# A fused attention and low-rank FFN layer: new projection order, attention output turned by TensorE, and an output projection that begins in the last head

**Profile.** How to read it: one execution, slowest core, us unless ns; L and a number is a source line. 1 busy time by engine, 2 the same in 40 slices (tenths; PEclk the granted TensorE clock), 3 DMA queues, 4 the chain that set the end, 5 groups by cost and what they waited for, 6 DMA issues and landing times.

```text
span 1655.8 us, 29031 instructions; the slowest of 8 cores (1638.9 to 1655.8 us)
## 1 busy us (share of the span) xinstructions
PE 1495.3 (90%) x10065; PEld 792.4 (48%) x10065; DVE 658.4 (40%) x1241; ACT 540.0 (33%) x931; POOL 236.8 (14%) x404
## 2 busy tenths in 40 slices
PE   4899999999988989989899898999968999999985
PEld 2444444444555555545555455555533444444442
DVE  6661222223433344333443334443412455445542
ACT  3541111100244444545445454555550110111110
POOL 0222443001110111102211122111120000000000
PEclk9999999999999999999999999999988999999996
DMA  9730222354920221111212012110097133334211
GB/s 240 233 52 11 39 38 37 78 105 77 150 39 11 36 42 33 25 28 36 43 33 40 13 36 43 36 30 13 18 167 196 27 127 111 105 104 128 102 52 76
DMA packets 92921, 116.37 MB, mean 70 GB/s; under 512 B 70640, under 2 KB 74864, under 8 KB 86128
## 3 DMA queue, kind: packets, MB, share of 16 engines
q1 hardware_dynamic: 80448, 75.58, 15.0%
q0 software_dynamic: 12336, 38.94, 14.9%
HBM read 115.70 MB, written 29.36 MB: 88 GB/s over the span
## 4 chain that ended last, share of the span: by engine, by line
PE 72%; DVE 9%; DMA 6%; DVEq 5%; issue 4%; ACT 3%; POOL 0%; SPq 0%; ACTq 0%; POOLq 0%
PE PS L503 20%; PE PS L679 14%; PE PS L603 8%; PE PS L701 5%; PE PS L723 5%; PE PS L703 5%; DMA AB<-kr_spill 3%; PE PS L645 3%; PE PS L614 3%; PE PS L673 3%; DMA attn_spill<-AB 2%; PE PS L668 2%; DVEq L966 2%; DVE AB L929 1%; PE PS L685 1%
## 5 line engine op out<-in xcount | busy, mean ns | idle before, releaser
L1093 ACT ACTIVATE AB<-PS,AF 128x512 bf16<-128x512 f32 (+3 forms) x640 | 394.9, 623 | 347.7 <-PE PS L703 328.8
L503 PE MATMUL PS<-AB 128*128 128x512 bf16 x1536 | 336.8, 382 | 5.2 <-ACT AB L988 5.2
L679 PE MATMUL PS<-AB 128*128 128x512 bf16 x1152 | 315.5, 382 | 4.9 <-DVE AB L913 4.5
L701 PE MATMUL PS<-AB 128*128 128x512 bf16 (+3 forms) x640 | 224.1, 350 | 26.3 <-ACT AB L1093 25.5
L603 PE MATMUL PS<-AB 128*128 128x512 bf16 x1024 | 232.9, 382 | 12.9 <-DMA AB<-attn_spill 12.9
L503 PEld LDWEIGHTS PS<-AB 128*128 128x128 bf16 x1536 | 150.7, 98 | 189.0 <-issue 12.5
L723 PE MATMUL PS<-AB 128*128 128x129 bf16 x2176 | 230.9, 221 | 4.5 <-POOL AB L451 4.3
L723 PEld LDWEIGHTS PS<-AB 128*128 128x128 bf16 x2176 | 168.1, 98 | 133.6 <-issue 23.4
L703 PE MATMUL PS<-AB 128*128 128x512 bf16 (+3 forms) x640 | 223.8, 350 | 0.0
L451 POOL TENSOR_TENSOR AB<-AB 128x128 bf16<-128x128 bf16 x256 | 117.8, 467 | 656.7 <-ACT AB L1093 655.5
L679 PEld LDWEIGHTS PS<-AB 128*128 128x128 bf16 x1152 | 111.7, 98 | 131.4 <-issue 11.4
(11 more groups left out here) (100 smaller groups left out, 1040.5 us busy)
## 6 DMA issues: line engine op xcount, KB each, us to landing
AB<-x SPq DMA_DIRECT2D x17, 1024.0 KB, 6.7
AF<-x SPq DMA_DIRECT2D x15, 1024.0 KB, 7.3
AB<-wab POOLq DMA_DIRECT2D x24, 512.0 KB, 7.0
out<-AB SPq DMA_DIRECT2D x9, 1024.0 KB, 4.3
AB<-ow POOLq DMA_DIRECT2D x16, 512.0 KB, 22.1
attn_spill<-AB SPq DMA_DIRECT2D x64, 128.0 KB, 2.0
out<-AF SPq DMA_DIRECT2D x7, 1024.0 KB, 4.4
AB<-qbn POOLq DMA_DIRECT2D x16, 384.0 KB, 6.9
```

What stands on the lines that cost most here:

```text
L503: m = e.matmul(PB(2 + u % NU), B(weight_at(n) + 128 * k, 128), B(O_LN1 + 2048 * k + 512 * g, 512), start=(k == 0), stop=(k == 15), skip_gr ...
L679: m = e.matmul(PB(bank), B(w + 128 * k, 128), B(O_QLAT + 2048 * k + 512 * part, 512), start=(k == 0), stop=(k == size - 1), skip_group_che ...
L701: e.matmul(PB(st % 2, o, w), B(A_KN + 2048 * b + 128 * j, 128), B(A_QN + 2048 * b + q0, w), start=True, stop=False, skip_group_check=True)
L1093: e.activation(B(A_P + 512 * (st % NP) + o, w), PB(st % 2, o, w), ACT.Exp, bias=F(F_NB + h % 2, 1), scale=SCALE).then_inc(S["exp_act"], 1)
```

**Timings so far.**

| what | value |
|---|---|
| time, median of 3 runs | 1659.09 us |
| profiled execution: its own time | 1658.0 us |
| its span, slowest core | 1655.8 us (others from 1638.9) |
| TensorE busy | 1495.3 us, 90% |
| VectorE busy | 658.4 us, 40% |
| ScalarE busy | 540.0 us, 33% |
| GpSimd busy | 236.8 us, 14% |

**Reference program.**

```python
# per core: x is [2048 tokens, 2048], 16 heads
h = layernorm(x)
q = rmsnorm(h @ q_a_w) @ q_b_w            # 1536 latent; 128 + 64 (rope) per head
kv_raw = h @ kv_a_w                       # 512 latent + 16 x 64 rope keys
kv = rmsnorm(kv_raw[:, :512]) @ kv_b_w    # per head 128 key + 128 value columns
p = softmax(causal(q k^T / sqrt(192)))
x2 = x + concat_heads(p @ v) @ o_w        # 2048 x 2048 projection
g = layernorm(x2)
sc = g @ Wr.T                             # 32 experts, the two best are kept
w = softmax(sc) * top2_mask(sc); w = w / (w.sum() + 1e-8)
hU = g @ U                                # 32 experts x rank 16 = 512
out = x2 + ((w * hU) @ V) * (0.9 + 0.2 * (w @ sigmoid(attr @ Wa)))
```

**Change tried.** The order of the projections of a head becomes kn, qr, first qn, nk, other qn, three v, nq, last v (before: kn, first qn, nk, other qn, qr, first v, nq, other v). Projection pieces end at step 36 of a head instead of 38. Each generation is transposed by TensorE three steps after it ended (four 128x128 transposes into its own PSUM banks), copied to SBUF by VectorE and stored to DRAM in the layout that the output projection wants, so the loads of the output stage are plain copies. In the last head, the loads of chunks 0 to 3 are issued after its first query group; 12 pieces of 4 matmuls of the output projection go into steps 28 to 39, five whole groups follow before the output stage, which makes two chunks (256 tokens). In the output stage 3.5 groups of the projection fall on a step (7 on two steps). The last three V products use four banks. The router of chunk c runs in step c+2, behind the first group's addition, instead of at the end of step c+1. The FFN weights are loaded in three parts in the last head, the four last blocks of output weights in one transfer, the ring of residual chunks has 7 places (5 before), and the last chunk is stored in four pieces.

```diff
-    order = kn + qn[:1] + nk + qn[1:] + qr + v[:1] + nq + v[1:]
+    order = kn + qr + qn[:1] + nk + qn[1:] + v[:3] + nq + v[3:]
...
-LAST_FILL = 38
+LAST_FILL = 36
+NAT, NX, EO, EO_STEP = 2, 7, 2, 28      # NAT was 3, NX was 5
...
+def ended(st):
+    h, n = divmod(st, NS)
+    qg, j, _ = STEPS[n]
+    return 4 * h + qg if j == 4 * qg + 3 else None
...
+def early_piece(n):
+    if n < EO_STEP:
+        return None
+    group, part = divmod(n - EO_STEP, 4)
+    return *divmod(group, 4), 4 * part, 4 * part + 4
+
+def o_done(i):
+    return min(4 * NTC, 4 * EO + 7 * i // 2)
+
+def o_bank(n):
+    return 6 + n % 2 if n < 4 * EO else n % 3
+
+def v_bank(c, g):
+    return g if c >= NTC - 3 else 3
...
 # sync: store of a generation, early loads, plain load of a chunk
+                    e.wait_ge(S["gt_ev"], n + 1)
+                    dst = attn_spill[4 * qg:4 * qg + 4, :, h, :].rearrange("c p t -> p c t")
...
+                    if n == 4 * (NH - 1):
+                        e.wait_ge(S["pj_ev"], G_BASE[NH])
...
+                        for c in range(3):
+                            sync_load_at(e, c)
+                            sync_load_x(e, c)
+                        sync_load_at(e, 3)
...
-            e.dma_start_transpose(dst, attn_spill[128 * c:128 * (c + 1), :]).then_inc(
+            e.dma_start(B(P_AT + 2048 * (c % NA), 2048),
+                        attn_spill[c].rearrange("p h t -> p (h t)")).then_inc(
                 S[f"at_in{c % NA}"], 16)
...
 # tensor: attention loop
+                    if h == NH - 1 and early_piece(n):
+                        pe_o(e, *early_piece(n))
+                    if ended(st - 3) is not None:
+                        pe_gen_t(e, ended(st - 3))
                     if st >= 1:
                         pe_pv(e, st - 1)
             pe_pv(e, NS * NH - 1)
-            e.wait_ge(S["wow"], 256)
-            e.wait_ge(S["at_ev"], 4 * NH)
+            for n in range((NS - EO_STEP) // 4, 4 * EO):
+                pe_o(e, *divmod(n, 4), 0, 16)
+                if n == (NS - EO_STEP) // 4:
+                    pe_gen_t(e, 4 * NH - 1)
+            e.wait_ge(S["gt_ev"], 4 * NH)
...
+        def pe_gen_t(e, gen):
+            e.wait_ge(S["at_ev"], gen + 1)
+            for i in range(4):
+                m = e.transpose(PBH(2 + 2 * (gen % 2), 128 * i, 128),
+                                B(A_AT + 512 * (gen % NAT) + 128 * i, 128), B(O_ID, 128))
+            m.then_inc(S["gt_pe"], 1)
...
 # tensor: scores of a head wait for kn, qn, qr instead of nq
-                e.wait_ge(S["pj_ev"], place(h, "nq") + 1)
+                e.wait_ge(S["pj_ev"], ready(h))
...
 # vector: output step
+            if i == NTC + 1:
+                dve_router(e, i - 2)
             for g in range(4):
...
+                if g == 1 and 2 <= i <= NTC:
+                    dve_router(e, i - 2)
+                if o_done(i) + g < o_done(i + 1):
+                    dve_x2(e, *divmod(o_done(i) + g, 4))
                 if i >= 3:
                     c = i - 3
                     e.wait_ge(S["out_pe"], 4 * c + g + 1)
-                    e.scalar_tensor_tensor(XR(c, g), PB(3), ST(S_F0 + c % 3), XR(c, g),
+                    e.scalar_tensor_tensor(XR(c, g), PB(v_bank(c, g)), ST(S_F0 + c % 3), XR(c, g),
                                            ALU.mult, ALU.add).then_inc(S["out_ev"], 1)
...
-            if 1 <= i <= NTC:
-                c = i - 1
-                scp = PB(7, 0, NE)
...
+        def dve_gen_t(e, gen):
+            e.wait_ge(S["gt_pe"], gen + 1)
+            if gen >= NAT:
+                e.wait_ge(S[f"at_st{gen % NAT}"], 16 * (gen // NAT))
+            e.tensor_copy(B(A_ATT + 512 * (gen % NAT), 512),
+                          PBH(2 + 2 * (gen % 2), 0, 512)).then_inc(S["gt_ev"], 1)
```

More of the change, by code:

```diff
@@ L56 @@
 NP = 6
-NAT = 3
+NAT = 2
+A_ATT = 87168
 P_UA = 41984
@@ L88 @@
 NF = 4592
-NX = 5
+NX = 7
+EO = 2
+EO_STEP = 28
 NA = 4
@@ L102 @@
         "set_rdy", "pj_pe", "pj_ev", "sq_rdy", "bp_rdy", "bl_act", "bs_act",
-        "bias_rdy", "s_pe", "exp_act", "mask_rdy", "pv_pe", "at_ev", "at_st0",
-        "at_st1", "at_st2", "o_pe", "x2_ev", "at_in0",
+        "bias_rdy", "s_pe", "exp_act", "mask_rdy", "pv_pe", "at_ev", "gt_pe",
+        "gt_ev", "at_st0", "at_st1", "o_pe", "x2_ev", "at_in0",
         "at_in1", "at_in2", "at_in3", "xr_in0", "xr_in1", "xr_in2", "xr_in3",
-        "xr_in4", "out_st0", "out_st1", "out_st2", "out_st3", "out_st4",
+        "xr_in4", "xr_in5", "xr_in6", "out_st0", "out_st1", "out_st2", "out_st3", "out_st4", "out_st5", "out_st6",
         "l2_var", "l2_log", "l2_rstd", "h2_rdy", "t2_pe", "t2_ev", "hu_pe",
@@ L214, with ready @@
 G_BASE = [sum(len(g) for g in GROUPS[:h]) for h in range(NH + 1)]
-LAST_FILL = 38
+LAST_FILL = 36
+def ended(st):
+    if not 0 <= st < NS * NH:
+        return None
+    h, n = divmod(st, NS)
+    qg, j, _ = STEPS[n]
+    return 4 * h + qg if j == 4 * qg + 3 else None
 def place(h, kind):
     return G_BASE[h] + max(n for n, g in enumerate(GROUPS[h]) if g[0] == kind)
+def ready(h):
+    return max(place(h, "qn"), place(h, "kn"), place(h, "qr") if h < NH - 1 else 0) + 1
 def fill_table(h):
@@ L281, in build @@
     kr_spill = nc.dram_tensor("kr_spill", [NH * DR, T], BF16, kind="Internal").ap()
-    attn_spill = nc.dram_tensor("attn_spill", [T, NH * DV], BF16, kind="Internal").ap()
+    attn_spill = nc.dram_tensor("attn_spill", [NTC, 128, NH, 128], BF16, kind="Internal").ap()
     ident_np = np.eye(128, dtype=ml_dtypes.bfloat16)
@@ L310, in build @@
         XRING = (F(F_XB, 2048), F(F_X2S, 2048), BF(89088, 2048), BF(A_QN, 2048),
-                 BF(A_QR, 2048))
+                 BF(A_QR, 2048), BF(74752, 2048), BF(78848, 2048))
         def XR(c, g):
@@ L354, in sync_program @@
                     n = 4 * h + qg
[L355 to L359, removed]
+                    e.wait_ge(S["gt_ev"], n + 1)
+                    dst = attn_spill[4 * qg:4 * qg + 4, :, h, :].rearrange("c p t -> p c t")
+                    e.dma_start(dst, B(A_ATT + 512 * (n % NAT), 512).rearrange(
+                        "p (c t) -> p c t", t=128)).then_inc(S[f"at_st{n % NAT}"], 16)
+                    if n == 4 * (NH - 1):
+                        e.wait_ge(S["pj_ev"], G_BASE[NH])
+                        for b in range(NAT):
+                            e.wait_ge(S[f"at_st{b}"], 16 * len(range(b, n + 1, NAT)))
+                        for c in range(3):
+                            sync_load_at(e, c)
+                            sync_load_x(e, c)
+                        sync_load_at(e, 3)
             for b in range(NAT):
                 e.wait_ge(S[f"at_st{b}"], 16 * len(range(b, 4 * NH, NAT)))
-            for c in range(NA):
-                sync_load_at(e, c)
+            for c in range(3, NX):
                 sync_load_x(e, c)
-            sync_load_x(e, NA)
+            for i in range(EO):
+                e.wait_ge(S["o_pe"], 4 * (i + 1))
+                sync_load_at(e, i + NA)
             for i in range(NTC + 3):
-                if i + NA < NTC:
-                    e.wait_ge(S["o_pe"], 4 * (i + 1))
-                    sync_load_at(e, i + NA)
+                for c in range(NTC - NA):
+                    if o_done(i) < 4 * (c + 1) <= o_done(i + 1):
+                        e.wait_ge(S["o_pe"], 4 * (c + 1))
+                        sync_load_at(e, c + NA)
                 if i >= 3:
                     c = i - 3
-                    e.wait_ge(S["out_ev"], 4 * (c + 1))
-                    e.dma_start(out[128 * c:128 * (c + 1), :], XRING[c % NX]).then_inc(
-                        S[f"out_st{c % NX}"], 16)
+                    sync_store_out(e, c)
                     if c + NX < NTC:
@@ L378, in sync_program, with sync_store_out @@
             for b in range(NX):
-                e.wait_ge(S[f"out_st{b}"], 16 * len(range(b, NTC, NX)))
+                e.wait_ge(S[f"out_st{b}"], 16 * (len(range(b, NTC, NX)) +
+                                                 (3 if b == (NTC - 1) % NX else 0)))
+        def sync_store_out(e, c):
+            parts = 4 if c == NTC - 1 else 1
+            w = D // parts
+            for g in range(parts):
+                e.wait_ge(S["out_ev"], 4 * c + 4 * (g + 1) // parts)
+                e.dma_start(out[128 * c:128 * (c + 1), w * g:w * (g + 1)],
+                            XRING[c % NX][:, w * g:w * (g + 1)]).then_inc(
+                    S[f"out_st{c % NX}"], 16)
         def sync_load_kr(e, h):
@@ L390, in sync_load_at @@
         def sync_load_at(e, c):
-            dst = B(P_AT + 2048 * (c % NA), 2048).rearrange("p (f t) -> p f t", t=128)
-            e.dma_start_transpose(dst, attn_spill[128 * c:128 * (c + 1), :]).then_inc(
+            e.dma_start(B(P_AT + 2048 * (c % NA), 2048),
+                        attn_spill[c].rearrange("p h t -> p (h t)")).then_inc(
                 S[f"at_in{c % NA}"], 16)
@@ L434, in gpsimd_program @@
                 if h == NH - 1:
[L435 to L445, removed]
```

(105 more changed lines are left out.)

**Effect.** Run time went up by 2.2%.

The change made the kernel slower: 1693.44 us (median of 4 runs, 1692.76 to 1694.45) against 1659.09 us before (median of 3, 1653.71 to 1660.78). The ratio on record is 1.0222 with a 95% interval of 1.0182 to 1.0261.

The account below looks back on a forecast made before the run. The prediction took TensorE to bound the kernel. Its terms, -18 us in attention, -16 at the seam, -8 in the output stage and -12 in the tail, sum to -54 from 1659: 1605 us, 8 in 10 between 1588 and 1632.

Parts of the forecast that it names:

- follow their evictions by three steps and should not wait: Attention: 256 added transposes, priced at 14 us of added TensorE work from 0.89 us per 16, with no waiting.
- 32 us off the waits at the norm sums: Attention: three or more projections before the norm-sum matmuls, instead of one, remove 32 of 38.6 us waiting for VectorE's squares.
- Clock: Seam and tail: TensorE ran at clock 0.72 and 0.71; at the seam, staying busy was to keep the clock up.
- Minus 16 us between attention and output projection: Seam: 256 tokens' projection placed across it keeps TensorE busy and its clock up, against a 12.9 us DMA wait; -16 us.
- Minus 8 us in the output stage: Output stage: later router and 3.5 instead of 4 projection groups per step give VectorE room, against 14.3 us idle; -8 us.
- 12 us in the tail: After 1600 us: four banks hide the eviction, last projections move ahead, last store is split; -12 us.
- The way to slower that was named: VectorE's 64 extra copies fall late, each holding TensorE's next value product 0.9 us (58 us); ending near 1677 us, chance unstated.
- 18 us: Attention of 16 heads: net gain forecast, 32 us off the norm-sum waits less 14 us of added transposes.
- 36 us for seam, output stage and tail: Behind attention: forecast gains of 16 us at the seam, 8 us in the output stage and 12 us in the tail.

**Why the prediction was wrong.**

The forecast was 1605 us, 54 us faster; measured were 1693.4 us, 34 us slower. Main cause: in 14 of the 16 heads VectorE waits for the next head's rope keys to arrive from DRAM, 55.0 us in all, and what stands behind it in its order now includes the division that feeds TensorE's new transposes, so TensorE waits 65.0 us and then restarts at half clock. With VectorE's squares of the keys put eight steps later, and nothing else changed, the kernel took 1616.8 us, 2.6% less than before the change; with the keys' load alone issued ahead of the store of the previous head's last query group, 1618.4 us in a single execution.

**The new transposes "follow their evictions by three steps and should not wait".** This is the step that failed: the prediction priced the transposes' work, 14 us, and put their wait at nothing. Three steps are enough for a division of 0.69 us, but not for what VectorE has ahead of it. The first query group of a head ends at step 3, where the last key projection also ends; before the division VectorE has to square the keys, and for that the rope keys must have landed. Their load stands on the sync queue behind the store of the previous head's last query group. That store used to wait for the division at the head's end and now waits for transposes and copy two steps into the next head, so the load itself also moved back. In one such place it was issued at 602.6 us and landed 7.1 us later, and TensorE idled 6.7 us. Fifteen waits at the transposes made 65.0 us, all but the first of them behind such a load; the work of the transposes was a small matter beside them.

**32 us off the waits at the norm sums,** by putting more projections between VectorE's squares and the matmuls that add them up. The waits did vanish there, all 38.6 us. But the row named only the last link, VectorE's square, and the prediction took the square's work for the whole cause. VectorE's own rows in the trace of before showed 40.6 us of waiting for the keys' load. With that load alone issued earlier in the kernel before, 38.6 us fell to 20.8 us and the kernel from 1655.9 to 1631.3 us. So about half of the wait was a late transfer. The new order did not make it come earlier, and it then held up what came next in VectorE's order.

**Clock.** It was in the sum only at the seam and in the tail. Busy time of TensorE in attention rose by 50.0 us. The added work is 14 us of transposes (256 at 0.89 us for 16) and 10.4 us of projection pieces (12 of 0.86 us); the remaining 25 us are matmuls stretched by the lower clock. With the keys' squares put eight steps later, 23 us of busy time went away again, with the same matmuls.

**Minus 16 us between attention and output projection.** The forecast was that the projection of 256 tokens, placed across this seam, would keep TensorE busy. Behind the last value product it did, but a wait of 12.9 us there became one of 25.2 us at step 28 of the last head's 40. The pieces of the projection that now run there need the first query group of the last head back from DRAM, and its store, 128 KB in 256-byte rows, took 37.7 us beside the weight loads, where 2.0 us is the median. The chain of waits of the kernel before shows the store of the same query group, at 31.0 us; the prediction did not use it. With the weight loads held until that store had landed, it took 5.2 us, but the weights themselves came late, and the wait only fell to 13.6 us. The Trainium skill (DMA: Bandwidth & Descriptors, "Queues, rings and completion order") says that each DMA engine takes turns between its queues packet by packet; a store of many small rows that slows down beside large loads agrees with it, though the turns themselves are not seen in any run here.

**Minus 8 us in the output stage and 12 us in the tail.** Right in direction, and rather too small. TensorE's idle time of 14.3 us in 340 us became none in a window of 295 us, and from the start of the last projection matmul to the end the kernel took 29 us (1663.5 to 1692.9) instead of 49 us (1607.1 to 1655.8). Behind the last value product everything took 358.3 us instead of 420.0 us. Of these 61.7 us, 10.4 us are pieces moved into attention, and some 18 us of the rest are the waits and the half clock of the old seam.

**The sum.** In attention: 14 us of transposes, 10.4 us of moved pieces, 65.0 us at the transposes and 25.2 us at the store, less 38.6 us at the norm sums, with 25 us of clock, is 101 us, against 98.5 us measured; the 25 us are themselves a remainder of the busy time, so this tests the waits and not the clock. With both the keys' squares later and the weight loads held back, the kernel took 1607.1 us. That this is so near to 1605 us is in part luck. Behind the last value product it gained 62 us, less 10.4 us of moved pieces some 51 us, where the prediction had 36 us for seam, output stage and tail; in attention it gained nothing beyond the moved pieces (813.0 us instead of 802.4), where the prediction had 18 us. Of this time 12.6 us are still waits for the last output weights, 10.2 us waits at the transposes and 3.9 us waits for masks. What the prediction left out was what the new consumers would wait for.

**The way to slower that was named,** copies falling late and holding up the next value product, did not happen: such waits come to 1.5 us in the whole trace. The time that it gave, 1677 us, counts the 14 us of transposes a second time (1605 + 58 us are 1663 us). It was nearer the measurement than the forecast by luck, as the loss had another reason.

**What to carry to other kernels.**

A row of waits names the last link only: before pricing a wait on an engine, look at what that engine was itself waiting for, and on which queue, behind what, the transfer was issued. When an instruction gets a new consumer, go through everything ahead of it in its engine's order, with the transfers that those wait for, since a late transfer holds up whatever is put behind it. When work is moved into a time of heavy loads, the small store that it depends on has to be priced by the rows of that time and not by its median.

**What was not expected of the hardware.**

A store of 128 KB in 256-byte rows took 37.7 us beside up to 6 MB of weight loads and 2.0 us in the median of all 64, about 19 times as long; the same store took 5.2 us with these loads held back. Idle times of TensorE of 4.3 us on average (65.0 us in 15) cost more than themselves: about 23 us of busy time went with them when most of them were taken away.
